# q and k read from their PSUM banks, the clamp on GpSimd, tokens split two tiles ahead, and the feed-forward over three banks, in a fused mixer and transformer kernel

## The chip, the cores and the metric

One core of one Trainium2 chip runs the whole program. The metric is the device time of one execution in microseconds (us); lower is better.

## The reference

The input is `x` of 8 sequences of 512 tokens with 128 channels. A Mamba-2 style mixer (`mixer_phase` in the kernel) comes first; the change does not touch it. Then come two layers, each on every sequence:

```python
h = shift_token(x)                       # second half of the channels is taken from the token before
q, k, v = split(h @ wqkv, 3)             # 8 heads of 64
q, k = l2norm(q) * qs, l2norm(k) * ksc   # t / clip(norm(t), 1e-12)
q, k = rotary_xpos(q, k)                 # x*cos*scale + rotate_half(x)*sin*scale, k with 1/scale
x = x + local_attention(q, k, v) @ wo    # windows of 64, each sees itself and the one before
h = layernorm(shift_token(x))
a, g = split(h @ w1 + b1, 2)             # 341 each
x = x + (a * gelu(g)) @ w2 + b2
```

## The kernel before

The layers run in `layers_phase`. A sequence `s` is four tiles `t` of 128 tokens, and all engines follow one written order per tile (`body`, unrolled for the first two and the last sequence of a layer, a loop for the others). Each engine works through its own list; semaphores (`has`) tie them together. A tile goes through a software pipeline four steps deep: in step `t`, `now` is the tile that is projected, `b1` the one before, whose scores are made, `b2` the one whose softmax is applied, and `b3` the one whose output is transposed.

TensorE, per step, in this order: project k, v and q (nine matmuls: tokens and weights are split into two float32r parts, `hT_parts` and `wqkv_parts`, and three products are summed); transpose q and k of `b1`; transpose the probabilities of `b2`; transpose the output of `b3`; PV of `b2`; scores of `b1`.

What the other engines do with a tile: ScalarE copies k and q from PSUM to `qk` and squares them to `sq` (`take`), copies v, makes the exponentials and empties the banks of the transposes. VectorE multiplies `qk` by the tables (`by_tables`: one cosine product of 512 columns and two sine products of 256 per q or k), sums the squares (`ssq`), clamps them (`ssq_c`), divides PV by its row sum (`o_tok`), and takes the maximum of the scores and subtracts it (`top`, `less`). GpSimd adds the two products (`qk_n`), raises the clamped sums to -0.5 (`rnorm`) and scales q and k by them; then TensorE may transpose them.

The feed-forward and the output projection of earlier sequences are cut into twelve pieces (`half`), put into numbered slots of the steps by `slots`: `wo`, `centre`, `var` and `rstd` (layer norm) for the sequence before, and `g0` to `g2`, `a0` to `a2`, `y` and `out` for the one before that. All share one PSUM bank, `psF`, so `f_bank` lets each piece begin only when its predecessor has been read. `tokens_of` on ScalarE and `rest_of_hT` on VectorE split the next sequence's tokens into two parts, in the last tile of the sequence before.

Names in the rows: `f_bank` is any PSUM bank of the layers; line 1029 is `product` (projections and feed-forward), 1112 and 1117 the q and k transposes, 1125 the probabilities', 1137 the output's, 1060 those of `out`, 1171 the scores, 1163 their mask.

## Time and profile before

| | before |
|---|---|
| median of 3 runs (lowest to highest) | 1152.8 us (1152.52 to 1154.03) |
| profiled execution: its time, its span | 1154.97 us, 1153.2 us |
| TensorE busy | 995.0 us (86%) |
| VectorE busy | 908.0 us (79%) |
| ScalarE busy | 756.0 us (66%) |
| GpSimd busy | 616.2 us (53%) |

The layers start at about 345 us of the span, and from the third sequence on each step repeats with a period of 46.0 to 46.2 us per sequence. A busy share over the whole span mixes the mixer, the steady part of the layers and their drain, so each is looked at by itself. A busy TensorE also holds time in which its pipeline fills. In the rows, PE is TensorE, PEld its weight load, DVE VectorE, ACT ScalarE and POOL GpSimd.

### The profile page before, as it was taken

Reading aid. Unit: us, or ns where it says so; the run is one execution under the profiler, and the core shown is the slowest. Engines: PE = TensorE matmul, PEld = TensorE weight load, DVE = VectorE, ACT = ScalarE, POOL = GpSimd, SP = SyncE. Lnnn points to the kernel's source line nnn. Section 1 sums busy time; section 2 is a strip of 40 time slices with the busy share of each in tenths; the row PEclk is TensorE's granted clock in tenths of the full one; section 3 lists DMA queues with packets and bytes.
Section 4 is the critical chain, followed back from the end, with each engine's and each line's share of the span. In section 5 each row is a group of like instructions: output and inputs, shape, how many; then the busy total and the mean of one; then the engine's idle time right before and its main releaser. Section 6 shows DMA issues by size and latency. Waiting matters only on the chain.

```text
span 1153.2 us, 30701 instructions
## 1 busy us (share of the span) xinstructions
PE 995.0 (86%) x10976; PEld 715.3 (62%) x10976; DVE 908.0 (79%) x1676; ACT 756.0 (66%) x1347; POOL 616.2 (53%) x440
## 2 busy tenths in 40 slices
PE   5988988998956678998988989989889899898866
PEld 2665666576644566666666666666666666676632
DVE  3577777767656989898898898988988989889731
ACT  4677667756714667677677686776776867767531
POOL 1432453244335765766666667666666676767500
PEclk9999999989986999999999999999999999999995
DMA  3300000000002010010110010101110101011000
GB/s 111 108 5 5 3 1 3 3 2 2 5 18 82 22 22 20 15 28 14 23 26 15 18 24 16 30 15 25 29 25 18 32 23 28 23 32 26 18 10 9
DMA packets 20941, 26.95 MB, mean 23 GB/s; under 512 B 3276, under 2 KB 13068, under 8 KB 20492
## 3 DMA queue, kind: packets, MB, share of 16 engines
q1 hardware_dynamic: 20876, 26.08, 9.0%
q8 instruction: 41, 0.67, 0.3%
q14 instruction: 24, 0.20, 0.1%
HBM read 8.28 MB, written 2.10 MB: 9 GB/s over the span
## 4 chain that ended last, share of the span: by engine, by line
PE 25%; DVE 17%; issue 15%; ACT 10%; POOL 2%; DVEq 1%; ACTq 0%; POOLq 0%
PE f_bank L1029 8%; PE f_bank L1039 5%; DVE f_by_cos L1460 3%; DVE f_ssq L1469 2%; PE f_bank L1125 2%; PE f_bank L1171 2%; DVE f_top L1508 2%; ACT f_probs L1269 2%; ACT L1269 1%; ACT L1241 1%; PE f_bank L1149 1%; ACT f_V_here L1262 1%; DVE f_by_sin L1465 1%; DVE f_by_sin L1464 1%; DVE f_o_tok L1495 1%
## 5 line engine op out<-in xcount | busy, mean ns | idle before, releaser
L1336 POOL TENSOR_TENSOR f_qk_n<-f_by_cos,f_by_sin 128x512 f32<-128x512 f32 x128 | 163.2, 1275 | 231.3 <-DVE f_by_sin L1465 183.3
L602 POOL TENSOR_SCALAR_AFFINE_SELECT m_AG<-m_AG 128x512 f32<-128x512 f32 x128 | 96.8, 779 | 179.7 <-DVE m_AG L764 179.7
L1340 POOL TENSOR_TENSOR f_rnorm<-f_ssq_c,f_half_neg 128x16 f32<-128x16 f32 x64 | 186.7, 2918 | 6.9
L1029 PE MATMUL f_bank<-f_wqkv_part,f_hT_part 128*128 128x512 f32 x576 | 152.1, 410 | 26.6 <-DVE f_hT_part L1382 23.8
L1460 DVE TENSOR_TENSOR f_by_cos<-f_qk,f_cos_t 128x512 f32<-128x512 f32 x128 | 133.4, 1042 | 12.8 <-ACT f_qk L1254 11.7
L1029 PEld LDWEIGHTS f_bank<-f_wqkv_part,f_hT_part 128*128 128x128 f32 x576 | 107.1, 193 | 58.1 <-issue 26.4
L1254 ACT ACTIVATE f_qk<-f_bank 128x512 f32<-128x512 f32 x128 | 76.1, 595 | 77.8 <-PE f_bank L1029 76.1
L764 DVE TENSOR_TENSOR m_AG<-m_G,m_decay 128x512 f32<-128x512 f32 x128 | 82.4, 685 | 56.2 <-PE m_G L432 42.5
L1344 POOL TENSOR_TENSOR f_qk_n<-f_qk_n,f_rnorm 128x1024 f32<-128x1024 f32 x64 | 121.9, 1905 | 6.9 <-POOL f_rnorm L1340 0.4
L1029 PE MATMUL f_bank<-f_h2n_part,f_w1s_part 128*128 128x512 f32 (+1 forms) x288 | 94.1, 437 | 22.6 <-ACT f_hid L1241 18.2
L1508 DVE TENSOR_REDUCE f_top<-f_bank 128x4 f32<-128x512 f32 x128 | 87.6, 684 | 28.1 <-PE f_bank L1171 27.6
L1510 DVE TENSOR_TENSOR f_less<-f_bank,f_top 128x512 f32<-128x512 f32 x128 | 88.5, 692 | 4.4
L432 PE MATMUL m_G<-m_CT,m_BT 64*128 64x128 f32 x1024 | 80.9, 301 | 10.5 <-DVE m_AG L764 10.3
L1278 ACT ACTIVATE f_PT<-f_bank 128x512 f32<-128x512 f32 x128 | 70.4, 611 | 27.5 <-PE f_bank L1125 27.4
L1469 DVE TENSOR_REDUCE f_ssq<-f_sq 128x8 f32<-128x512 f32 x128 | 86.5, 675 | 0.0
L432 PEld LDWEIGHTS m_G<-m_CT,m_BT 64*128 64x128 f32 x1024 | 68.7, 203 | 28.0 <-issue 27.3
L1269 ACT ACTIVATE f_probs<-f_less 128x512 f32<-128x512 f32 x128 | 76.1, 632 | 9.4 <-DVE f_less L1510 8.8
L1125 PE MATMUL f_bank<-const,f_probs 128*128 128x128 f32 x512 | 71.9, 283 | 8.8 <-ACT f_probs L1269 8.8
L1256 ACT ACTIVATE f_sq<-f_bank 128x512 f32<-128x512 f32 x128 | 76.3, 596 | 0.0
L547 ACT ACTIVATE m_decay<-m_diff 128x512 f32<-128x512 f32 x128 | 69.5, 600 | 9.9 <-PE m_diff L449 9.8
L1149 PE MATMUL f_bank<-f_V_prev,f_PT 128*64 128x65 f32 x1024 | 73.3, 225 | 0.4 <-issue 0.4
L1149 PE MATMUL f_bank<-f_V_here,f_PT 128*64 128x65 f32 x1024 | 73.3, 225 | 0.0
(163 smaller groups left out, 2318.3 us busy)
## 6 DMA issues: line engine op xcount, KB each, us to landing
f_V_prev<-f_V_here SPq DMA_DIRECT2D x112, 130.0 KB, 2.2
f_w<-wf SPq DMA_DIRECT2D x2, 1557.0 KB, 6.9
X<-x SPq DMA_DIRECT2D x8, 256.0 KB, 2.9
out<-X SPq DMA_DIRECT2D x8, 256.0 KB, 2.3
m_w_whole<-wm SPq DMA_DIRECT2D x1, 1096.0 KB, 7.1
const<-consts SPq DMA_DIRECT2D x1, 816.0 KB, 4.9
m_of_i<-m_cum_parts SPq DMA_DIRECT2D x48, 8.0 KB
m_of_j<-m_cum_parts SPq DMA_DIRECT2D x48, 8.0 KB
```

Of the source, the lines that this page charges most:

```text
L432: mm = pe.matmul(psG[e][:, cols], BT[r, p, cols], CT[r, p, cols], start=True, stop=True)
L602: pool.affine_select(ag, ag, pattern=[[0, NT], [1, P]], compare_op=ALU.is_ge, fill=0.0, base=0, channel_multiplier=-1).then_inc(causal_don ...
L1029: mm = pe.matmul(out, stationary(a), moving(b), start=(i == 0), stop=(i == 2))
L1125: mm = pe.transpose(psS[e][:, p * P:(p + 1) * P], probs[:, e * 4 + p, :], ident)
L1149: mm = pe.matmul(psV[e][r, p * (DH + 1):(p + 1) * (DH + 1)], PT[:, e * 4 + p, r], V[:, u, 2 * p + e, :], start=True, stop=True)
L1269: act.activation(probs[:, h, :], less[:, h, :], ACT.Exp).then_inc(probs_done[0], 1)
L1336: pool.tensor_tensor(qk_n[:, part], by_cos[:, part], by_sin[:, part], ALU.add).then_inc(rot_done[0], 1)
L1340: pool.tensor_tensor(rnorm[:, :], ssq_c[:, :], half_neg[:, :], ALU.pow).then_inc(rnorm_done[0], 1)
L1344: pool.tensor_tensor(heads, heads, rnorm[:, :].unsqueeze(2).broadcast_to([P, 2 * HEADS, DH]), ALU.mult).then_inc(unit_done[0], 1)
L1460: dve.tensor_tensor(c, x, cos_t[:, G[0], u, i, :].unsqueeze(1).broadcast_to([P, HEADS, DH]), ALU.mult).then_inc(cos_done[0], 1)
L1469: dve.tensor_reduce(ssq[:, i * HEADS:(i + 1) * HEADS], sq[:, i, :].rearrange("p (h d) -> p h d", d=DH), AX.X, ALU.add).then_inc(ssq_done[0 ...
L1508: dve.tensor_reduce(top[:, h], scores, AX.X, ALU.max).then_inc(top_done[0], 1)
```

## The change

The copies of k and q to `qk` go. k, q and v each keep a bank of their own (`psK`, `psQ`, `psV_oT`), VectorE's products read the first two directly after ScalarE's square, and write to `rot`, which has two buffers; GpSimd adds in place. The sums of squares come after both rotary halves, and the clamp moves from VectorE to GpSimd, with a no-operation in front. The transposes of q and k go to the banks that PV uses (`psU`, `psW`), the output's to v's bank. TensorE's order per step is now v, k, slot A, q, output transposes of `b3`, slot B, q and k transposes, probabilities, slot C, PV, scores. The feed-forward pieces use `psF`, `psK` or `psQ` by name; in the latter two a piece waits for the sine product of the tile in hand, and the next projection for the piece's reader. `out` moves from the third to the fourth tile, `y` and `wo` stay in the third. The tokens' first part is made in the second tile of the sequence before and the rest in the third, into a buffer of its own (`odd`), which makes the loop take two sequences at a time.

```diff
-        ps0, ps1, ps2, psF, psE, psO, psU, psW = (ps(f"f_bank{i}") for i in range(8))
+        psK, psQ, psV_oT, psF, psE, psO, psU, psW = (ps(f"f_bank{i}") for i in range(8))
         psS, psV = (psE, psO), (psU, psW)
...
-        f_order = {"wo": (x2_done, 1), "centre": (h2sq_done, 1), "var": (ve_done, 1), "rstd": (h2n_done, 1),
-                   "g0": (gelu_done, 1), "g1": (gelu_done, 2), "g2": (gelu_done, 3),
-                   "a0": (hid_done, 1), "a1": (hid_done, 2), "a2": (hid_done, 3), "y": (y_done, 1),
-                   "out": (out_done, 1)}
-        names = list(f_order)
+        names = ["wo", "centre", "var", "rstd", "g0", "g1", "g2", "a0", "a1", "a2", "y"]
+        f_bank = {name: psF for name in names}
+        f_bank.update(wo=psK, rstd=psK, g1=psK, a1=psK, g2=psQ, a2=psQ, out=psF)
...
-        slots = {(2, 3): ("wo", 1), (3, 1): ("centre", 1), (3, 2): ("var", 1), (3, 3): ("rstd", 1),
-                 (0, 2): ("g0", 2), (0, 3): ("g1", 2), (0, 4): ("g2", 2),
-                 (1, 1): ("a0", 2), (1, 2): ("a1", 2), (1, 3): ("a2", 2), (2, 1): ("y", 2), (2, 2): ("out", 2)}
-
-        def f_slot(l, s, t, n, do):
-            if (t, n) in slots:
-                name, back = slots[t, n]
+        slots = {(2, "C"): [("wo", 1)], (3, "A"): [("centre", 1)], (3, "B"): [("var", 1)],
+                 (3, "C"): [("rstd", 1), ("out", 2)], (0, "B"): [("g0", 2)], (0, "C"): [("g1", 2), ("g2", 2)],
+                 (1, "B"): [("a0", 2)], (1, "C"): [("a1", 2), ("a2", 2)], (2, "A"): [("y", 2)]}
+
+        def f_slot(l, s, t, at, do):
+            for name, back in slots.get((t, at), ()):
...
-                with eng.Fori(2, NB - 1) as s:
-                    body(l, s)
-                body(l, NB - 1)
+                with eng.Fori(2, NB - 2, 2) as s:
+                    body(l, s, 0)
+                    body(l, s + 1, 1)
...
-            def half(name, G):
-                bank = f_bank(pe, name, G)
+            def half(name, G, now):
+                bank = f_bank[name]
+                if now and bank is psK:
+                    has(pe, sin_done, now[0], 2 * now[1] + 1)
+                elif now and bank is psQ:
+                    has(pe, sin_done, now[0], 2 * now[1] + 2)
...
-                    pe.wait_ge(b1_done, 2 * (G[0] + 1))
+                    has(pe, hid_done, G, -1)
...
                     has(pe, h2n_rest_done, G)
+                    if name[0] == "a":
+                        has(pe, gelu_done, G, int(name[1]) + 1)
...
-                        if not b2:
-
-                            has(pe, sq_done, G, 2 * u - 1)
-                            has(pe, v_done, G, u)
-                        has(pe, tq_done, G, u - 1)
-                        project(ps0[:, :], 512).then_inc(k_full[0], 1)
-                        has(pe, tk_done, G, u - 1)
-                        project(ps1[:, :], 1024).then_inc(v_full[0], 1)
+                        has(pe, v_done, G, u)
                         has(pe, ot_done, G, u - 3)
-                        has(pe, sq_done, G, 2 * u)
-                        project(ps2[:, :], 0).then_inc(q_full[0], 1)
-                    f_slot(l, s, t, 1, half)
+                        project(psV_oT[:, :], 1024).then_inc(v_full[0], 1)
+                        has(pe, sin_done, G, 2 * u - 1)
...
+                        elif u == 3 and one:
+                            has(pe, x2_done, one)
+                        project(psK[:, :], 512).then_inc(k_full[0], 1)
+                    slot("A")
+                    if now:
+                        G, u = now
+                        has(pe, sin_done, G, 2 * u)
...
+                        project(psQ[:, :], 0).then_inc(q_full[0], 1)
...
+                        for p in range(4):
+                            mm = pe.transpose(psV_oT[:, p * P:(p + 1) * P], o_tok[:, p * P:(p + 1) * P], ident)
+                        mm.then_inc(ot_full[0], 1)
+                    slot("B")
...
-                        if now:
-                            has(pe, sq_done, G, 2 * (u + 1) + 1)
-                        else:
-                            has(pe, tk_done, G, u)
-                        for p in range(4):
-                            mm = pe.transpose(ps0[:, p * P:(p + 1) * P], qk_n[:, p * P:(p + 1) * P], ident)
-                        mm.then_inc(tq_full[0], 1)
-                        if now:
-                            has(pe, v_done, G, u + 2)
-                        for p in range(4):
-                            mm = pe.transpose(ps1[:, p * P:(p + 1) * P], qk_n[:, 512 + p * P:512 + (p + 1) * P], ident)
-                        mm.then_inc(tk_full[0], 1)
+                        if b3:
+                            has(pe, o_done, b3[0], 2 * b3[1] + 2)
+                        for half_of, bank, full in ((0, psU, tq_full), (1, psW, tk_full)):
+                            for p in range(4):
+                                at = half_of * 512 + p * P
+                                mm = pe.transpose(bank[:, p * P:(p + 1) * P], rot[:, u % 2, at:at + P], ident)
+                            mm.then_inc(full[0], 1)
...
-                    f_slot(l, s, t, 2, half)
-                    if b3:
...
-                        mm.then_inc(ot_full[0], 1)
+                    slot("C")
...
+                            if b1:
+                                has(pe, (tq_done, tk_done)[e], b1[0], b1[1] + 1)
...
-                        def take(half_of, bank, full):
-                            has(act, full, G, u + 1)
-                            has(act, sin_done, G, 2 * u - half_of)
-                            act.activation(qk[:, half_of, :], bank[:, :], ACT.Copy).then_inc(qk_done[0], 1)
-                            has(act, ssq_done, G, 3 * u - 1 - half_of)
-                            act.activation(sq[:, half_of, :], bank[:, :], ACT.Square).then_inc(sq_done[0], 1)
-
-                        take(1, ps0, k_full)
...
+                        act.activation(V_here[:, u, :, 0:DH], psV_oT[:, :].rearrange("p (h d) -> p h d", d=DH),
+                                       ACT.Copy).then_inc(v_done[0], 1)
+                        squares(1, psK, k_full, 1)
+                    f_slot(l, s, t, "A", half)
...
-                    f_slot(l, s, t, 1, half)
+                        exponential(0)
                     if now:
-                        take(0, ps2, q_full)
+                        squares(0, psQ, q_full, 2)
                     if b2:
+                        exponential(1)
+                    if b3:
...
                                        ACT.Copy).then_inc(tq_done[0], 1)
+                    if b2:
+                        take_scores_T(0)
...
-                    if t == NT - 1 and seq_back(l, s, -1):
-
-                        tokens_of(seq_back(l, s, -1))
-                    if b3:
...
-                    f_slot(l, s, t, 4, half)
+                    if b2:
+                        take_scores_T(1)
+                    if t == 1 and seq_back(l, s, -1):
+                        if seq_back(l, s, 1):
+                            has(act, q_full, seq_back(l, s, 1), NT)
+                        tokens_of(seq_back(l, s, -1), 1 - odd)
...
-                            has(pool, tk_full, G, u)
-                            pool.tensor_tensor(qk_n[:, part], by_cos[:, part], by_sin[:, part],
+                            pool.tensor_tensor(rot[:, u % 2, part], rot[:, u % 2, part], by_sin[:, part],
                                                ALU.add).then_inc(rot_done[0], 1)
...
+                        pool.nop(nofuse=True)
+                        pool.tensor_scalar(ssq_c[:, :], ssq[:, :], 1e-24, None, ALU.max).then_inc(clamp_done[0], 1)
+                        has(pool, clamp_done, G, u + 1)
...
-                        x = qk[:, i, :].rearrange("p (h d) -> p h d", d=DH)
...
+                        x = bank[:, :].rearrange("p (h d) -> p h d", d=DH)
+                        c = rot[:, u % 2, i * 512:(i + 1) * 512].rearrange("p (h d) -> p h d", d=DH)
...
-                        has(dve, qk_done, G, 2 * u + n)
+                        has(dve, sq_done, G, 2 * u + n)
+                        has(dve, turned, G, u - 1)
+                        dve.tensor_tensor(c, x, cos_t[:, G[0], u, i, :].unsqueeze(1).broadcast_to([P, HEADS, DH]), ALU.mult)
                         has(dve, rot_done, G, 2 * u + n - 2)
-                        dve.tensor_tensor(c, x, cos_t[:, G[0], u, i, :].unsqueeze(1).broadcast_to([P, HEADS, DH]),
-                                          ALU.mult).then_inc(cos_done[0], 1)
-                        if n == 2:
-                            f_slot(l, s, t, 2, half)
                         dve.tensor_tensor(sn[:, :, 0:32], x[:, :, 32:64], tabs[:, :, 0:32], ALU.mult)
                         dve.tensor_tensor(sn[:, :, 32:64], x[:, :, 0:32], tabs[:, :, 32:64],
                                           ALU.mult).then_inc(sin_done[0], 1)
...
+                    def sums_of_squares(i, n):
...
-                        by_tables(1, 1)
-                    f_slot(l, s, t, 1, half)
+                        by_tables(1, psK, tk_full, 1)
+                    f_slot(l, s, t, "B", half)
                     if now:
-                        by_tables(0, 2)
-                        G, u = now
-                        has(dve, ssq_done, G, 3 * u + 2)
-                        has(dve, rnorm_done, G, u)
-                        dve.tensor_scalar(ssq_c[:, :], ssq[:, :], 1e-24, None, ALU.max).then_inc(ssq_done[0], 1)
-                    else:
-                        f_slot(l, s, t, 2, half)
+                        by_tables(0, psQ, tq_full, 2)
+                    if t == 2 and seq_back(l, s, -1):
+                        rest_of_hT(seq_back(l, s, -1), 1 - odd)
+                    if now:
+                        sums_of_squares(1, 1)
+                        sums_of_squares(0, 2)
+                    f_slot(l, s, t, "A", half)
+                    f_slot(l, s, t, "C", half)
...
                                               ALU.mult).then_inc(o_done[0], 1)
-                    f_slot(l, s, t, 3, half)
-                    if t == NT - 1 and seq_back(l, s, -1):
-                        rest_of_hT(seq_back(l, s, -1))
+                    if t == NT - 1 and seq_back(l, s, 1):
+                        G = seq_back(l, s, 1)
+                        has(dve, h2n_first_done, G)
+                        dve.tensor_tensor(h2n_parts[1][:, :], h2n[:, :], h2n_parts[0][:, :].bitcast(F32),
+                                          ALU.subtract).then_inc(h2n_rest_done[0], 1)
```

## Rows read from the trace of the kernel before

**Rows 1.** Busy time of each engine in two steady sequences and the first one.
```profile
core 0: us, PE busy (x) PEld busy (x) DVE busy (x) ACT busy (x) POOL busy (x), PEclk, DMA share, GB/s
546.20:592.40 46.20, 41.95 (x440) 30.93 (x439) 40.71 (x79) 33.17 (x61) 30.57 (x18) 1.00 0.09 20
961.00:1007.00 46.00, 42.15 (x442) 31.13 (x441) 41.06 (x80) 32.97 (x60) 30.25 (x18) 1.00 0.11 26
372.00:420.00 48.00, 32.71 (x441) 26.74 (x439) 47.54 (x80) 32.65 (x62) 32.94 (x19) 0.99 0.12 27
```

**Rows 2.** TensorE's waits in four steady sequences (869 to 1053.2): total, times, longest.
```profile
PE f_bank L1029 <- DVE f_hT_part L1382: 6.7, 4, 1.7
...
PE f_bank L1029 <- ACT f_hid L1241: 4.3, 4, 1.1
...
PE f_bank L1125 <- ACT f_probs L1269: 2.6, 4, 0.7
...
PE f_bank L1163 <- ACT f_kT L1288: 0.8, 4, 0.2
```

**Rows 3.** The page's chain that ended last, by engine.
```profile
PE 25%; DVE 17%; issue 15%; ACT 10%; POOL 2%; DVEq 1%; ACTq 0%; POOLq 0%
```

**Rows 4.** TensorE in order of time, first tile of a sequence: start, length, instruction, [idle before].
```profile
995.27 2.34 PE L1029 MATMUL f_bank<-f_wqkv_part,f_hT_part 128*128 128x512 f32 x9 [1.69 <-DVE f_hT_part L1382]
...
999.43 0.95 PE L1029 MATMUL f_bank<-f_h2n_part,f_w1s_part 128*128 128x512 f32 x3
1000.21 0.60 PE L1137 MATMUL f_bank<-const,f_o_tok 128*128 128x128 f32 x4
...
1002.97 0.96 PE L1029 MATMUL f_bank<-f_h2n_part,f_w1s_part 128*128 128x512 f32 x3 [1.07 <-ACT f_hid L1241]
...
1006.12 1.31 PE L1029 MATMUL f_bank<-f_wqkv_part,f_hT_part 128*128 128x512 f32 x5
```

**Rows 5.** VectorE and GpSimd in order of time, same sequence.
```profile
972.67 0.69 DVE L1510 TENSOR_TENSOR f_less<-f_bank,f_top 128x512 f32<-128x512 f32 x1
973.28 1.43 DVE L1460 TENSOR_TENSOR f_by_cos<-f_qk,f_cos_t 128x512 f32<-128x512 f32 x1
...
998.41 0.69 DVE L1460 TENSOR_TENSOR f_by_cos<-f_qk,f_cos_t 128x512 f32<-128x512 f32 x1
...
1000.28 1.47 DVE L1460 TENSOR_TENSOR f_by_cos<-f_qk,f_cos_t 128x512 f32<-128x512 f32 x1
...
972.26 1.90 POOL L1344 TENSOR_TENSOR f_qk_n<-f_qk_n,f_rnorm 128x1024 f32<-128x1024 f32 x1
...
999.93 1.27 POOL L1336 TENSOR_TENSOR f_qk_n<-f_by_cos,f_by_sin 128x512 f32<-128x512 f32 x1 [2.60 <-DVE f_by_sin L1465]
...
1006.89 1.91 POOL L1344 TENSOR_TENSOR f_qk_n<-f_qk_n,f_rnorm 128x1024 f32<-128x1024 f32 x1
```

**Rows 6.** Groups by line, four steady sequences: busy, mean ns, idle before.
```profile
L1460 DVE TENSOR_TENSOR f_by_cos<-f_qk,f_cos_t 128x512 f32<-128x512 f32 x32 | 31.6, 986 | 3.7 <-ACT f_qk L1254 3.7
...
L1510 DVE TENSOR_TENSOR f_less<-f_bank,f_top 128x512 f32<-128x512 f32 x32 | 22.1, 692 | 1.1
...
L1254 ACT ACTIVATE f_qk<-f_bank 128x512 f32<-128x512 f32 x32 | 19.0, 594 | 17.8 <-PE f_bank L1029 17.5
...
L1482 DVE TENSOR_SCALAR f_ssq_c<-f_ssq 128x16 f32<-128x16 f32 x16 | 12.5, 780 | 1.9
...
L1241 ACT ACTIVATE f_hid<-f_bank,f_b1s 128x512 f32<-128x512 f32 x8 | 5.6, 699 | 0.0
...
L1241 ACT ACT_TABLE_LOAD x4 | 5.1, 1283 | 0.1
```

**Rows 7.** GpSimd's groups in the whole span, two of them.
```profile
L602 POOL TENSOR_SCALAR_AFFINE_SELECT m_AG<-m_AG 128x512 f32<-128x512 f32 x128 | 96.8, 779 | 179.7 <-DVE m_AG L764 179.7
...
L1313 POOL MEMSET f_half_neg<- 128x16 f32 x1 | 0.1, 112 | 3.3 <-POOLq L75 3.3
```

**Rows 8.** TensorE in the drain, in order of time.
```profile
1110.96 0.66 PE L1060 MATMUL f_bank<-const,f_y_last 128*128 128x128 f32 x4 [0.84 <-DVE f_y_last L1435]
...
1130.93 1.65 PE L1029 MATMUL f_bank<-f_h2n_part,f_w1s_part 128*128 128x512 f32 x3 [0.78 <-ACT f_hid L1241]
```

More of the change, by code:

```diff
@@ L918, in has @@
             eng.wait_ge(c[0], (l * NB + s + 1) * c[1] + (c[1] if k is None else k))
[L920 to L929 removed]
+        def f_wait(eng, name, G):
+            if name == "out":
+                has(eng, out_full, G)
+            else:
+                has(eng, f_full, G, names.index(name) + 1)
+            return f_bank[name]
         def place(l, n):
@@ L1075, in half, with body, slot, project @@
                     mm = product(bank[0:r, :], lambda a: w1s_parts[a][:, G[0], at:at + r], lambda b: h2n_parts[b][:, :])
-                mm.then_inc(f_full[0], 1)
-            def body(l, s):
+                mm.then_inc(out_full[0] if name == "out" else f_full[0], 1)
+            def body(l, s, odd):
+                two, one = seq_back(l, s, 2), seq_back(l, s, 1)
                 for t in range(NT):
                     now, b1, b2, b3 = (tile_back(l, s, t, k) for k in range(4))
+                    def slot(at):
+                        f_slot(l, s, t, at, lambda name, G: half(name, G, now))
+                    def project(out, at):
+                        return product(out, lambda a: hT_parts[a][:, odd, t * P:(t + 1) * P],
+                                       lambda b: wqkv_parts[b][:, l, at:at + 512])
                     if now:
@@ L1242, in half, with body, squares, exponential @@
                                    bias=b1s[0:r, G[0], 3 + c:4 + c]).then_inc(gelu_done[0], 1)
-            def body(l, s):
+            def body(l, s, odd):
                 for t in range(NT):
                     now, b1, b2, b3 = (tile_back(l, s, t, k) for k in range(4))
+                    def squares(half_of, bank, full, n):
+                        G, u = now
+                        has(act, full, G, u + 1)
+                        has(act, ssq_done, G, 2 * u + n - 2)
+                        act.activation(sq[:, half_of, :], bank[:, :], ACT.Square).then_inc(sq_done[0], 1)
+                    def exponential(e):
+                        G, u = b2
+                        h = slice(e * 4, e * 4 + 4)
+                        has(act, less_done, G, 2 * u + e + 1)
+                        has(act, pt_full, G, 2 * u + e - 1)
+                        act.activation(probs[:, h, :], less[:, h, :], ACT.Exp).then_inc(probs_done[0], 1)
```

153 lines of the change are left out of this document (72 added, 81 removed).

## The prediction

> **What bounds the kernel now.** I read the busy time by stretch first. In a steady sequence of the layers TensorE is busy for 42.15 of 46.0 us and VectorE for 41.06; ScalarE and GpSimd have a third of their time free [rows 1]. So two engines stand within 5 us of the period, and shaving one alone need not help. Then I read the waits over four sequences: what TensorE itself waits for is little and well named [rows 2]. Per sequence it is 1.7 us for the second part of the tokens, 1.1 us for a gelu that must empty the one feed-forward bank, 0.65 us for the first exponentials, 0.2 us for kT. With some tenths more at y and `wo` this is the 3.85 us by which the period exceeds TensorE's busy time. The page's chain agrees that no single engine is the bound: TensorE 25%, VectorE 17%, ScalarE 10% [rows 3]. Last I read one sequence in order of time. TensorE's row of the projections at 995.27 has the 1.69 us in front, the gate matmul at 1002.97 the 1.07 us [rows 4]. On VectorE the cosine product is uneven: 0.69 us at 998.41, but 1.43 and 1.47 us where GpSimd was in an elementwise instruction when it started; each time it ends about 0.55 us after that instruction does, so it waits for it. The subtraction `less` at 972.67, whose large operand lies in PSUM, runs beside the same GpSimd multiplication in 0.69 us [rows 5].
>
> Outside the steady part: in the first sequences, which have no feed-forward, VectorE is busy 47.54 of 48 us [rows 1], and in the drain the gate matmuls alternate with their gelus, 0.78 us of idle TensorE each time [rows 8].
>
> **The change, part by part.** The profiled execution took 1154.97 us, its span 1153.2; the median of the runs shown is 1152.8, 2.2 below the execution. Two layers of eight sequences pass; from the third on, 14 of them, each carries a whole feed-forward and takes 46.0 to 46.2 us.
>
> *TensorE.* Its matmuls stay the same in number and shape, so its busy time, 42.15 us, is the floor of a period. Tokens split two tiles earlier: ScalarE does its part at the end of tile 1, VectorE its two subtractions in tile 2, and the projection that needs them comes two tiles later, some 20 us. The 1.7 us go. Gates on three banks: g1 and g2 no longer wait for the gelu before them; they wait for the sine products of this tile, which are done by then (below). The 1.1 us go. What is late next is the gelu itself: K of tile 1 needs g1's. ScalarE does table load, g0 and g1 in 1.28 + 0.7 + 0.7 after its last copy [rows 6], about 2.7 us, while TensorE has the second half of PV, the scores and V, an estimated 2.6; and g2 runs before PV. I count nothing; uncovered it costs some tenths once a sequence. The output's transposes move to the fourth tile, and with them the wait for y goes.
>
> What stays or is new: the exponentials of tile 1 still come behind a table load (0.5 us, near its 0.65 now). In tile 3 the rstd matmuls now stand ahead of PV, so the chain var, VectorE's eps, GpSimd's power shows; GpSimd does the k addition first (1.28 us). I estimate 0.4 us from placing var and rstd in that order. Sum: 42.15 + 0.5 + 0.4 = 43.05 us for 46.1, or 3.0 per sequence; 14 sequences give **42 us**.
>
> *VectorE.* Per tile two cosine products go from 986 ns on average to that of a PSUM reader, 692 [rows 6]; the trace has none in this form, but `less` has the same size, engine and a PSUM operand. Upper bound: the locked 1.47 us; lower: nothing below 0.68, the undisturbed one. The clamp leaves (780 ns). Together 0.59 + 0.78 = 1.37 us a tile, 5.5 a sequence: 41.1 becomes 35.6. In the steady part this buys nothing itself, as TensorE's 42.15 is above it. In the first two sequences, where VectorE sets the pace, seven tiles at 1.37 would give 9.6; TensorE and the first tile's chain take part of it, and I take **7 us** (0 to 9.6).
>
> The Trainium skill speaks against PSUM operands here: "VectorE: DVE Perf Modes", in the section on the TRN2 errata, gives VectorE 120 fixed cycles with a PSUM source and 58 with an SBUF one, an estimated 65 ns more at 0.96 GHz on each rotary instruction. Rows 5 and 6 do not show it: 0.69 from either place. By the page the six products of a tile would be 0.39 us longer, VectorE's sequence 37.2 us, still under TensorE's, and the seven tiles of the first sequences would keep 2.7 us of what they are to give: the sum would be 1103.
>
> *ScalarE* loses eight copies of 594 ns per sequence [rows 6]. It wasn't the bound; the gain is that the rotary starts from the square instead. VectorE now reads after the square (the same bank), so the start is about the same.
>
> *GpSimd* gains the clamp. No row has it; the nearest of the same 128x16 is the memset, 112 ns, the upper bound the 128x512 select, 779 ns [rows 7]. By its size I take 0.2 us with its wait, four times a sequence, on a queue with 15 us free. But it stands in a chain that matters: scores, top and less, rotary, addition, clamp, power, scaling, and then the q and k transposes of the next tile. Now the scaling ends 10.4 us after the cosine product starts (998.41 to 1008.80, [rows 5]). After the change the sum of squares of k stands behind the q products (0.6 less) and the second cosine product isn't held (0.78 less), and the clamp adds 0.2: 9.2 us. The first cosine product starts 2.9 us after the scores (four instructions of 0.69). So the tile is ready 12.1 us after the scores. TensorE reaches its transposes one step of work (9.6 us: 995.27 to 1006.12 less its 1.28 us of waits, [rows 2, 4]) plus V, K, Q (2.3), the output transposes (0.5) and a0 (0.8, both from 999.43 and 1000.21) later: 13.2 [rows 4]. The chain is hidden by 1.1, by 0.5 with the clamp at 0.78. The sine products that K, Q and the feed-forward wait for end about 4.2 (k) and 5.5 (q) after the scores; TensorE asks for them after those and sixteen transposes (1.9, from 997.5 to 999.43), so at 5.5 for the k bank and 6.3 for the q bank; the next tile's projections come at 10. Hidden as well, by little where q is late.
>
> In tile 2 VectorE waits in slot C for `wo` with the output products, top and less queued behind it; these need PV and the scores, which TensorE puts after `wo` anyway, so nothing more is late.
>
> *Drain.* g0 to g2 and a0 to a2 of the last sequence run back to back instead of each behind its reader: five waits of 0.8 us go [rows 8], and `wo` no longer stands behind the last-but-one output's transposes, 1.3 us. **5.5 us.**
>
> Sum: 42 + 7 + 5.5 = 54.5 us; 1154.97 - 54.5 = 1100.5 for the profiled execution, 1098 against the median. I say **1100 us**.
>
> **The rivals.**
>
> *The GpSimd chain takes TensorE's wait.* Today the k addition also waits for the old transposes, and the scaling ends 13.5 us after the first projection starts (995.27 to 1008.80). If it stays that long, with 0.73 us for V in front, the transposes of a tile with short slots come at 14.3 instead of 13.2: 1.1 us in one or two tiles of four, some 1.7 per sequence, 24 us in all: 1124. For it: those 13.5 us are longer than the 10.85 from one tile's first projection to the next one's, so the chain ends close to its use even today. Against: the 1.4 us that leave VectorE's part of it. The price of new semaphore waits in TensorE's queue lands here too.
>
> *No change:* each removed wait reappears at the next of those engines, and the period stays 46: 1153. It needs VectorE to be the bound, at 41.06 busy of 46; but its load falls by 5.5.
>
> *Slower:* reading PSUM three times is dearer than rows show. If the rotary products cost what the locked one costs (1.45 for 512, an estimated 0.75 for 256), each rotary of a bank rises by 1.4 us, eight times 1.4 is 11.2 us a sequence: VectorE needs 46.8 and, as it holds the banks, TensorE stands behind it. With ordinary waits, 47.5 a period: 1155 + 14 x 1.4, about 1175. It decides from 0.42 us more on each of 24 products. Against it: 0.69 for `less`.
>
> **How the numbers follow.** Forecast (1085 to 1113) 0.58; GpSimd chain or other new waits (1113 to 1132) 0.22; still lower than 1085, where even the exponentials' and rstd's waits vanish, 0.06; between 1132 and a small gain, 0.02; no change 0.04; slower 0.08. The range leaves out below 1085 and above 1132, 0.20: 1085 to 1132. Faster by over 0.2% (what a measurement of this kernel can tell from no change) 0.88, within it 0.04, slower 0.08.
>
> **What would show it.** TensorE's waits for the token rest and for gelu gone, its busy time per sequence 42 with a period of 43; cosine products at 0.69 with no long ones; VectorE 35 to 36 per sequence; GpSimd's clamp at 0.1 to 0.3; gates 1.6 us apart in the drain. Wrong if TensorE waits for `f_rot` transposes over 1 us a sequence, for sine products at the gates, or if the cosine rows come out over 0.9.

## The result, and the profile after

The changed kernel takes 1074.74 us (median of four runs, 1073.12 to 1076.68); beside it the kernel before took 1152.66 (1151.21 to 1154.03). The ratio is 0.9325, interval 0.9305 to 0.9345. The time lies 10 us below the predicted range: the direction was right, the size was not. The profiled execution took 1074.18 us, its span 1072.3, which is 80.9 less than before.

VectorE's residual addition of `wo` (L1441 after, L1417 before) marks every sequence once, so the span splits between its 16 starts. The columns give each stretch before, after and the difference (us):

| stretch | before | after | difference |
|---|---|---|---|
| start to the first q/k/V projection | 351.0 | 348.1 | -2.9 |
| to the first `wo` addition | 72.7 | 66.3 | -6.4 |
| to the second | 51.1 | 45.1 | -6.0 |
| 13 steady intervals | 600.1 | 551.2 | -48.9 |
| last interval | 41.6 | 35.5 | -6.1 |
| last addition to the end | 36.7 | 26.2 | -10.5 |

A steady interval is 41.2 to 41.8 us instead of 45.8 to 46.4, but two of the 13 are 47.78 and 47.34, where their neighbours in the same layer are 41.4 and 41.8: something new costs 12.0 us there. The 2.9 ahead of the layers is no effect of the change: the kernel before with its loop written out, run later, starts its first projection at 348.26, and over all traces of this study that start lies between 346.1 and 351.2.

Busy time of each engine in the same columns as [rows 1]: an early sequence, and two steady intervals.

```profile
372.00:420.00 48.00, 40.33 (x485) 31.64 (x485) 41.29 (x83) 29.12 (x54) 37.46 (x25) 0.96 0.11 24
560.40:601.77 41.37, 40.83 (x439) 30.92 (x439) 36.46 (x75) 29.73 (x52) 31.86 (x22) 1.00 0.11 24
898.14:939.93 41.79, 41.26 (x443) 31.30 (x443) 36.94 (x76) 29.74 (x52) 31.86 (x22) 1.00 0.13 30
```

TensorE is busy for all but half a microsecond of a period. The same number of recorded matmuls has 40.83 and 41.26 us of busy time where [rows 1] has 41.95 and 42.15. All TensorE's waits in four sequences (560.4 to 725.77), against [rows 2]:

```profile
PE f_bank L1148 <- ACT f_probs L1271: 1.3, 4, 0.3
PE f_bank L1050 <- POOL f_rstd L1342: 0.9, 4, 0.2
```

The waits for the tokens, the gelu and kT are gone; exponentials and the reciprocal root stay, 0.33 and 0.23 us a sequence. The groups on which the prediction had put a price, same stretch, against [rows 6]:

```profile
L1538 DVE TENSOR_TENSOR f_less<-f_bank,f_top 128x512 f32<-128x512 f32 x32 | 22.1, 692 | 1.1
L1484 DVE TENSOR_TENSOR f_rot<-f_bank,f_cos_t 128x512 f32<-128x512 f32 x32 | 21.9, 685 | 5.4 <-ACT f_sq L1264 5.4
L1406 DVE TENSOR_TENSOR f_hT_part<-XT,f_hT_part 64x511 fp32r<-64x511 f32 x4 | 6.7, 1669 | 0.1
L1361 POOL TENSOR_SCALAR f_ssq_c<-f_ssq 128x16 f32<-128x16 f32 x16 | 4.0, 253 | 8.3 <-DVE f_ssq L1494 8.2
```

The cosine product from PSUM takes 685 ns, every time; the clamp on GpSimd 253. The second token subtraction, whose operands lie in SBUF, takes 1.67 us at its new place, where it took 0.69 before: it is held, that is, it started while GpSimd was adding and ended 0.55 us after that addition.

TensorE in order of time, the jump back of the loop in the first layer:

```profile
511.57 1.04 PE L1184 MATMUL f_bank<-f_kT,f_qT 64*64 64x128 f32 x32
516.80 4.20 PE L1022 MATMUL f_bank<-f_wqkv_part,f_hT_part 128*128 128x512 f32 x9 [4.19 <-issue]
```

This is the long interval: at a sequence's first projection TensorE stands still for 4.19 us with nothing to wait for that the profile shows (it calls that "issue"), and the nine projections after it take 4.20 instead of the 2.35 they take at 898.07. The second layer has the same stall at 854.64, 3.84 us. The two stalls are 8.0 of the 12.0 us. The rest came with a lower granted clock: it fell while TensorE stood still, and the nine projections ran at 0.50, the lower of the clock's two levels. (In the second layer it fell just behind the stall.)

```profile
516.80:521.00 4.20, 4.20 (x10) 3.23 (x11) 0.41 (x1) 1.71 (x3) 0.00 (x0) 0.50 0.16 34
```

Last the drain, against [rows 8], and its granted clock (the last columns of these views are clock, DMA share, GB/s):

```profile
1057.94 5.73 PE L1022 MATMUL f_bank<-f_h2n_part,f_w1s_part 128*128 128x512 f32 x18 [1.38 <-DVE f_h2n_part L1527]
1064.52 2.84 PE L1064 MATMUL f_bank<-f_hid,f_w 128*128 128x512 f32 x6 [0.84 <-DVE f_hid L1452]
```

```profile
1057.90:1064.50 6.60, 5.73 (x18) 4.04 (x18) 2.13 (x3) 2.56 (x4) 0.00 (x0) 0.78 0.16 42
1057.94:1060.82 2.88, 2.88 (x7) 2.23 (x8) 0.00 (x0) 1.15 (x2) 0.00 (x0) 0.50 0.35 95
1060.82:1063.67 2.85, 2.85 (x13) 1.80 (x11) 1.34 (x2) 1.37 (x2) 0.00 (x0) 1.00 0.01 2
```

The 18 gate and value matmuls run as one stretch. Its mean granted clock of 0.78 is a mixture: the lower level, 0.50, up to 1060.82 and the upper one from there on. Before, the same 18 took from 1128.5 to 1143.1 with a gap after each three, at the lower level throughout, and the six of `y` took 5.10 us where they now take 2.84:

```profile
1128.50:1143.10 14.60, 9.71 (x18) 4.57 (x18) 2.25 (x3) 2.56 (x4) 0.00 (x0) 0.50 0.00 0
1143.19 5.10 PE L1065 MATMUL f_bank<-f_hid,f_w 128*128 128x512 f32 x6 [0.93 <-DVE f_hid L1428]
```

### The profile page after: what moved, and what is told of

It reads as the page before. It is cut to its first block, busy times and chain, and to the rows that moved or that the text cites. A ratio compares the mean times of both kernels' runs of the same rounds, so it can differ in the third digit from the quotient of the medians.

```text
span 1072.3 us, 30139 instructions
## 1 busy us (share of the span) xinstructions
PE 971.7 (91%) x10976; PEld 712.9 (66%) x10976; DVE 827.1 (77%) x1612; ACT 700.4 (65%) x1219; POOL 635.8 (59%) x504
## 4 chain that ended last, share of the span: by engine, by line
PE 36%; POOL 12%; issue 10%; DVE 8%; ACT 3%; POOLq 0%; DVEq 0%; ACTq 0%
PE f_bank L1022 14%; POOL f_rnorm L1364 5%; PE f_bank L1163 5%; PE f_bank L1184 4%; PE f_bank L1064 4%; POOL f_rot L1368 3%; PE f_bank L1148 2%; POOL f_rot L1356 2%; PE f_bank L1140 2%; DVE f_hT_part L1406 2%; PE f_bank L1050 2%; DVE f_ssq L1494 2%; PE f_bank L1176 1%; POOL f_rstd L1342 1%; ACT f_sq L1264 1%
## 5 line engine op out<-in xcount | busy, mean ns | idle before, releaser
L1356 POOL TENSOR_TENSOR f_rot<-f_rot,f_by_sin 128x512 f32<-128x512 f32 x128 | 169.0, 1325 | 129.6 <-DVE f_by_sin L1487 129.4
L1022 PE MATMUL f_bank<-f_wqkv_part,f_hT_part 128*128 128x512 f32 x576 | 172.7, 438 | 10.9 <-issue 10.9
L1368 POOL TENSOR_TENSOR f_rot<-f_rot,f_rnorm 128x1024 f32<-128x1024 f32 x64 | 121.8, 1903 | 9.2
L1484 DVE TENSOR_TENSOR f_rot<-f_bank,f_cos_t 128x512 f32<-128x512 f32 x128 | 87.7, 685 | 32.4 <-ACT f_sq L1264 29.9
L1277 ACT ACTIVATE f_V_here<-f_bank 128x512 f32<-128x512 f32 x64 | 38.3, 599 | 90.9 <-PE f_bank L1022 90.9
L1022 PE MATMUL f_bank<-f_h2n_part,f_w1s_part 128*128 128x512 f32 (+1 forms) x288 | 84.0, 420 | 3.4 <-DVE f_b1s L1417 1.8
L1163 PEld LDWEIGHTS f_bank<-f_V_prev,f_PT 128*64 128x64 f32 x1024 | 65.0, 138 | 29.2 <-issue 26.8
L1494 DVE TENSOR_REDUCE f_ssq<-f_sq 128x8 f32<-128x512 f32 x128 | 81.5, 679 | 0.5
L1140 PE MATMUL f_bank<-const,f_rot 128*128 128x128 f32 x512 | 69.2, 279 | 12.9 <-POOL f_rot L1368 12.7
L1297 ACT ACTIVATE f_PT<-f_bank 128x512 f32<-128x512 f32 x128 | 77.9, 610 | 3.0 <-PE f_bank L1148 2.4
```

The costliest lines, as they stand in the source:

```text
L1022: mm = pe.matmul(out, stationary(a), moving(b), start=(i == 0), stop=(i == 2))
L1140: mm = pe.transpose(bank[:, p * P:(p + 1) * P], rot[:, u % 2, at:at + P], ident)
L1163: mm = pe.matmul(psV[e][r, p * (DH + 1):(p + 1) * (DH + 1)], PT[:, e * 4 + p, r], V[:, u, 2 * p + e, :], start=True, stop=True)
L1356: pool.tensor_tensor(rot[:, u % 2, part], rot[:, u % 2, part], by_sin[:, part], ALU.add).then_inc(rot_done[0], 1)
L1368: pool.tensor_tensor(heads, heads, rnorm[:, :].unsqueeze(2).broadcast_to([P, 2 * HEADS, DH]), ALU.mult).then_inc(unit_done[0], 1)
L1494: dve.tensor_reduce(ssq[:, i * HEADS:(i + 1) * HEADS], sq[:, i, :].rearrange("p (h d) -> p h d", d=DH), AX.X, ALU.add).then_inc(ssq_done[0 ...
```

## Experiments

Theory A: the jump back costs the 12.0 us, and the gain itself is TensorE's removed waits, one by one, as predicted. Against it stood three rivals for where the gain comes from: no single part, the VectorE reads from PSUM, the GpSimd chain. Most of the kernels below have the loop over sequences written out, so that the jump is out of the way. "x over y" below is a difference of medians. Beside these kernels the kernel before had medians from 1152.2 to 1154.3, so a difference of 2 us can be chance.

**The loop written out.**

```
-                with eng.Fori(2, NB - 2, 2) as s:
-                    body(l, s, 0)
-                    body(l, s + 1, 1)
-                body(l, NB - 2, 0)
-                body(l, NB - 1, 1)
+                for s in range(2, NB):
+                    body(l, s, s % 2)
```

In the kernel after: 

> The changed kernel with the loop over sequences written out, nothing else. Two of its steady sequences were 47.8 and 47.3 us between the residuals of wo instead of 41.4 and 41.8, both where the loop jumps back for the first time, with TensorE idle for 4 us and waiting for nothing that the profile shows. Theory A, the jump of a loop body of two sequences causes it: 2 x 6 us go, about 1062.5, and no interval is over 42.5. Rival, the stall belongs to that place in the sequence of instructions whatever the loop: it stays, about 1075.

Measured 1063.66 us, ratio 0.9223 (0.9208 to 0.9238), 11 below the kernel after; the thirteen steady intervals are all 41.2 to 41.8. In the kernel before, whose loop body is one sequence: 

> The kernel before with its loop over sequences written out, nothing else. Its trace shows no idle stretch at the loop's jump, so theory A (the jump costs only where the body is two sequences long) expects 1150 to 1155 us. If every jump costs a little that the rows hide, it falls by 5 to 15 us.

Measured 1152.88, ratio 1.0004 (0.9988 to 1.0019): no change. And the kernel before with a loop body of two sequences (`Fori(2, NB - 2, 2)`, one jump a layer): 

> The kernel before with a loop body of two sequences and one jump back in each layer, as the kernel after has it, nothing else. If a body of that length costs 6.2 us at each jump back, whatever the kernel, the time rises by 12 us over the kernel before's, 1161 to 1168. Rival: the stall belongs to the kernel after, or TensorE's slack in the kernel before swallows it: 1150 to 1157.

Measured 1159.35, 6.8 us more, between the two. Two intervals are longer, 49.4 and 48.5 for 46.0, so the stall is there: at the first place (480 to 545) and at the second (860 to 930) TensorE stands with "issue" in front.

```profile
PE f_bank L1031 <- issue: 4.1, 1, 4.1
PE f_bank L1031 <- issue: 3.2, 1, 3.2
```

So a jump over a body of two sequences stalls TensorE in either kernel. The stalls are nearly as long as in the kernel after, 7.2 us for 8.0; the kernel before has other waits there already, the 1.7 us for the tokens among them, and loses about half as much.

**The tokens split late again** (in the written-out kernel after; ScalarE's part and VectorE's subtractions back in the fourth tile).

```
-                    if t == 1 and seq_back(l, s, -1):
+                    if t == NT - 1 and seq_back(l, s, -1):
...
-                    if t == 2 and seq_back(l, s, -1):
-                        rest_of_hT(seq_back(l, s, -1), 1 - odd)
...
+                    if t == NT - 1 and seq_back(l, s, -1):
+                        rest_of_hT(seq_back(l, s, -1), 1 - odd)
```

> The unrolled changed kernel with the tokens split in the fourth tile again (ScalarE at the end of its list of that tile, VectorE before top and less). Theory A, TensorE sets the pace and each wait taken from it pays in full: the wait for the token rest is back, 1.5 to 2.5 us in each of 15 sequences, with a period of 43 to 44 us; 25 to 38 us over the unrolled kernel. Rival B, VectorE's load set the pace before and its relief is the gain: VectorE does the same work, so the period stays within 0.5 us and the time within 8 us of the unrolled kernel.

Measured 1087.82, 24.2 over the written-out kernel, just under theory A's 25. That 1.7 us in 14 sequences would give the same is chance: the interval after the first `wo` addition grows by 3.7 us, a period of the first layer by 1.2 and one of the second by 2.9 (41.8 to 44.65). The waits in the first layer (545.38 to 715.71, four sequences) show the tokens with 1.0 us; in the second the exponentials wait again as well.

```profile
PE f_bank L1019 <- DVE f_hT_part L1403: 4.0, 4, 1.0
```

**The copies of q and k back** (VectorE reads them; the bank is free after the square; two pairs of buffers share their room).

```
+                        has(act, sin_done, G, 2 * u + n - 2)
+                        act.activation(qk[:, half_of, :], bank[:, :], ACT.Copy).then_inc(qk_done[0], 1)
...
-                        x = bank[:, :].rearrange("p (h d) -> p h d", d=DH)
+                        x = qk[:, i, :].rearrange("p (h d) -> p h d", d=DH)
```

> The unrolled changed kernel with ScalarE's copies of q and k to SBUF again and VectorE's products reading those; two scratch buffers share memory with others to make room. Theory A: cosine products that meet GpSimd's additions are held again (mean near 0.9 to 1.0 us), VectorE is busy for 38 to 39 us a sequence, but TensorE at 41.3 still sets the pace: the period rises by 0 to 0.7 us, 0 to 10 us in all, some of it in the first sequences. Rival B, VectorE's relief is the gain: 2 us a sequence or more, over 28 us.

Measured 1117.6, 54 over the written-out kernel and far above theory A's bound; rival B's number came in. The period is 44.4. Cosine products and TensorE's waits in four sequences (563.45 to 741.51):

```profile
L1484 DVE TENSOR_TENSOR f_rot<-f_qk,f_cos_t 128x512 f32<-128x512 f32 x32 | 37.2, 1164 | 1.1 <-ACT f_qk L1262 1.1
```

```profile
PE f_bank L1048 <- POOL f_rstd L1342: 6.4, 4, 1.8
PE f_bank L1138 <- POOL f_rot L1368: 2.8, 4, 0.7
PE f_bank L1146 <- ACT f_probs L1271: 2.3, 4, 0.6
```

VectorE and GpSimd in order of time show how the 1.8 us arise:

```profile
611.15 1.91 POOL L1368 TENSOR_TENSOR f_rot<-f_rot,f_rnorm 128x1024 f32<-128x1024 f32 x1
...
614.35 1.72 POOL L1356 TENSOR_TENSOR f_rot<-f_rot,f_by_sin 128x512 f32<-128x512 f32 x1 [1.29 <-DVE f_by_sin L1487]
616.04 1.20 POOL L1342 TENSOR_TENSOR f_rstd<-f_var_eps,f_half_neg 128x4 f32<-128x4 f32 x1
```

```profile
612.25 1.35 DVE L1484 TENSOR_TENSOR f_rot<-f_qk,f_cos_t 128x512 f32<-128x512 f32 x1
...
614.19 0.15 DVE L1444 TENSOR_SCALAR f_var_eps<-f_bank 128x4 f32<-128x4 f32 x1
...
614.86 1.50 DVE L1486 TENSOR_TENSOR f_by_sin<-f_qk,f_sin_t 128x256 f32<-128x256 f32 x1
```

The cosine product starts while GpSimd multiplies and ends 0.54 us after it; the k sine products and eps come behind it in VectorE's queue. GpSimd's list has the k addition ahead of the power for the root: the addition can start only at 614.35, overlaps the q sine product of 614.86, takes 1.72 us for 1.27, and the power begins at 616.04. The addition in turn holds that sine product (1.50 us for 0.41). To part ScalarE's time from this hold, the copies were made, but read by nobody:

```
+                        act.activation(qk[:, half_of, :], bank[:, :], ACT.Copy)
```

> The written-out kernel after, in which ScalarE copies every q and k half to SBUF ahead of its square, as in the kernel with the copies, but nobody reads the copy: VectorE's products read the PSUM banks. Theory D (the 54 us of the copies came from the SBUF products, which GpSimd's additions and multiplications hold, 1.10 us where a product from PSUM takes 0.68): the time returns to within 12 us of the written-out kernel's 1063.7, the cosine row is 0.68 us again and TensorE waits under 0.3 us per sequence for the reciprocal root. Rival E (the copies cost by ScalarE's time, 8 x 0.59 us a sequence ahead of the squares): it stays above 1100 us.

Measured 1091.21, 27.5 over the written-out kernel: neither theory, half of each. The cosine row is 686 ns again and the wait for the root is gone; what stays (552.25 to 724.5, four sequences) is ScalarE's own lateness:

```profile
PE f_bank L1146 <- ACT f_probs L1270: 5.0, 8, 0.8
```

So of 54 us some 27 are eight copies in front of squares and exponentials, and 26 the hold on the products. This split is by subtraction: in this kernel VectorE's products start after copy and square, with the copies read after the copy alone, so ScalarE's part may be smaller and the hold's larger. A control for the shared buffers: 

> The written-out kernel after with the two pairs of buffers shared that the kernels with copies share for room (the normalised residual with its square, the last layer's result with the tables), nothing else. No row waits for them: 1060 to 1067. If sharing is what costs in the kernels with copies, it is 1075 or more.

Measured 1064.75: they cost nothing.

**Copies and late tokens together.** 

> The written-out kernel with the copies (1117.6) and, beside them, the tokens split in the fourth tile again. Theory F (the early split gains only where VectorE has room; with the copies it lost 24 us in the kernel before, so it loses in this order too): faster than with the copies alone, 1092 to 1110. Rival G (in the kernel before it was the place in the order that lost; here TensorE waits for the late tokens again, 24 us as without the copies): 1132 to 1146.

Measured 1127.8, 10.2 over the copies alone: both theories missed. In the first layer the period doesn't move (44.5 for 44.4), so there the early split is worth nothing once the copies are back. In the second layer two intervals are 1.4 to 1.6 us longer; the last three of it are 3.2 to 4.4 longer, and each of them holds a stretch at the lower clock (0.51 from 998.3 to 1001.7, for one).

Four written-out kernels (1063.7, 1087.8, 1117.6 and 1127.8) give both changes with and without the other. The early split is worth 10 us beside the copies and 24 beside the bank reads; the bank reads are worth 40 us with late tokens and 54 with early ones. With both undone, 1127.8 is still 25 below the kernel before written out: that is what the order, the banks, `out`'s place and the clamp bring together. No run parts the first three. In the traces 18 of the 25 lie in the last interval and the drain.

**Early tokens alone, in the kernel before** (written out; two buffers, split at the places of the change; the two pairs of shared buffers as above).

```
-                    if t == NT - 1 and seq_back(l, s, -1):
-                        tokens_of(seq_back(l, s, -1))
...
+                    if t == 1 and seq_back(l, s, -1):
+                        if seq_back(l, s, 1):
+                            has(act, q_full, seq_back(l, s, 1), NT)
+                        tokens_of(seq_back(l, s, -1))
...
-                    if t == NT - 1 and seq_back(l, s, -1):
+                    if t == 2 and seq_back(l, s, -1):
                         rest_of_hT(seq_back(l, s, -1))
```

> The kernel before with its loop written out and its tokens split two tiles ahead into two buffers, nothing else of the change. If the waits of TensorE for the split are worth what they show in the rows (1.7 us in each of 14 sequences), the time falls by 24 us to about 1130; if VectorE or GpSimd is what sets the period before, the time falls by less than 8 us and another wait grows by as much.

Measured 1176.65, ratio 1.0221 (1.0199 to 1.0244): 24 us slower. Both theories had it falling. A period is 47.6 for 46.1 where the granted clock is 1.00 (714.17 to 904.59); earlier, from 480 to 680, it is 48.0 at a granted clock of 0.95, so a small part of the 24 is the clock. The wait for the tokens is gone, and this stands in its place (same four sequences):

```profile
PE f_bank L1124 <- ACT f_probs L1268: 6.5, 12, 0.7
PE f_bank L1111 <- POOL f_qk_n L1344: 6.4, 4, 1.6
```

The exponentials are late because they wait for VectorE's `less`, in the same sequences:

```profile
ACT f_probs L1268 <- DVE f_less L1510: 9.3, 12, 1.5
```

In order of time, VectorE's split, then TensorE's transposes of the next tile:

```profile
905.20 0.67 DVE L1381 TENSOR_TENSOR f_hT_part<-XT,f_hT_part 64x512 fp32r<-64x512 f32 x1
905.89 2.30 DVE L1382 TENSOR_TENSOR f_hT_part<-XT,f_hT_part 64x511 fp32r<-64x511 f32 x1
908.22 0.69 DVE L1508 TENSOR_REDUCE f_top<-f_bank 128x4 f32<-128x512 f32 x1
```

```profile
921.76 0.66 PE L1111 MATMUL f_bank<-const,f_qk_n 128*128 128x128 f32 x4 [1.59 <-POOL f_qk_n L1344]
```

The split, 3 us with its hold, pushes back `top` and `less` and with them the exponentials, then rotary, GpSimd's chain and so the transposes. That chain had hardly any slack in the kernel before, as its trace shows: GpSimd's scaling ends at 1006.89 + 1.91 = 1008.80 [rows 5], and TensorE uses it 0.13 us later, after 0.15 at the tile before. At the other two tiles of a sequence it is 0.45 and 1.45.

```profile
997.49 0.66 PE L1112 MATMUL f_bank<-const,f_qk_n 128*128 128x128 f32 x4
...
1008.93 0.65 PE L1112 MATMUL f_bank<-const,f_qk_n 128*128 128x128 f32 x4
```

**The clamp.** Back on VectorE in the written-out kernel after (four lines, its wait for the power with it): 

> The unrolled changed kernel with the clamp on VectorE again, behind the sums of squares. Theory A: VectorE gains 0.7 us a tile with a wait for GpSimd's addition, under TensorE's pace: 0 to 5 us. Rival B: 3 us a sequence, about 40 us. Rival C, GpSimd's chain to the transposes set the pace in the changed kernel: the clamp leaves it and the time falls by 2 to 6 us.

Measured 1060.23, ratio 0.9192 (0.9177 to 0.9208), 3.4 below the written-out kernel, with the same periods (41.34 and 41.77): the steady part doesn't see the clamp, and it is the fastest kernel of the study. Theory A had a rise. Rival C's number came in, but not its mechanism, as the period would have fallen; the two traces differ by only 1.0 us, and that in the drain. What the 3.4 is stays open, but moving the clamp to GpSimd brought no gain. The other way round, on GpSimd in the kernel before: 

> The kernel before with its loop written out (1152.9) and the clamp on GpSimd, nothing else. Theory H (in the kernel before VectorE sets the pace together with TensorE, so what leaves VectorE counts although TensorE is busier): the clamp's 0.8 to 0.87 us a tile, 3.3 us a sequence, come back at least in part, 1115 to 1143. Rival I (TensorE's own waits set the period, VectorE's relief buys nothing in the steady part, as the prediction had it): 1149 to 1156.

Measured 1151.51, ratio 0.9996: theory H missed. VectorE is relieved, but TensorE's waits only change their names (659.41 to 843.32, four sequences):

```profile
PE f_bank L1111 <- POOL f_qk_n L1347: 4.3, 8, 0.9
PE f_bank L1028 <- DVE f_hT_part L1385: 3.4, 4, 0.9
```

The tokens' 6.7 us of [rows 2] are halved, and the chain takes them. With the early tokens as well: 

> The kernel before with its loop written out, the clamp on GpSimd and the tokens split two tiles ahead. Theory H: with VectorE relieved the early split no longer loses 24 us; it stands within 8 us of the clamp alone, or gains. Rival I: it loses 24 us against the clamp alone as it did without it.

Measured 1191.99, ratio 1.0348 (1.0318 to 1.0379): 40 us over the clamp alone, more than either theory had. In the first four steady intervals a period is 48.1 for 45.9; from 824 to 1152 the granted clock is 0.95 and the intervals are up to 50.2. Taking 0.8 us a tile from VectorE does not save the early split. As the clamp then stands in GpSimd's chain, this is no clean test of VectorE's load.

**One bank for the feed-forward again**, every piece waiting for the reader of the one before it, in the new order.

```
-        f_bank.update(wo=psK, rstd=psK, g1=psK, a1=psK, g2=psQ, a2=psQ, out=psF)
+        f_bank.update(out=psF)
...
+                elif name == "g1":
+                    has(pe, gelu_done, G, 1)
```

> The written-out kernel after with all pieces of the feed-forward in one bank again, each waiting for the engine that reads the piece before it, in the places of the new order. If three banks matter, TensorE waits again for the engines that read the one bank, a microsecond or more at several pieces of each sequence: 20 to 80 us over the written-out kernel's 1063.7. Rival: the pieces lie far enough apart in the order already and the time stays within 8 us.

Measured 1307.74, ratio 1.1344: 244 us over the written-out kernel, three times the upper end. Four sequences (589.72 to 821.43) have:

```profile
PE f_bank L1046 <- DVE XT L1458: 16.5, 4, 4.1
PE f_bank L1019 <- ACT f_hid L1252: 16.3, 8, 3.3
```

`y`'s reader holds up the next sequence's `wo`, and the gelu of one gate the next gate, twice a sequence; the granted clock is 0.90 in the same stretch. The new order can't be had without the banks. What the banks would bring in the old order wasn't tried.

## Why the prediction was too high

*"Its busy time, 42.15 us, is the floor of a period"*: this step failed. Busy time of TensorE isn't fixed by its matmuls. Over four first-layer sequences of 1754 to 1764 recorded matmuls, all at a granted clock of 1.00, it was 162.97 us in the written-out kernel, 164.06 with late tokens, 166.09 with the unread copies, 165.74 with the copies read, and 167.87 before: 40.7 to 42 a sequence, least where TensorE waits least.

```profile
546.20:730.80 184.60, 167.87 (x1755) 123.82 (x1754) 163.50 (x313) 132.86 (x242) 122.33 (x69) 1.00 0.09 21
540.05:705.45 165.40, 162.97 (x1758) 123.58 (x1756) 145.47 (x298) 118.89 (x208) 127.34 (x85) 1.00 0.11 24
```

The first of these is the kernel before, the second the written-out kernel after. A stretch that ends in a wait includes the modelled end of its last matmul, which in a closed stream lies under the next. The traces fit this: in these windows TensorE's work breaks off 28 times before and 12 times in the written-out kernel. The last matmul of each such stretch, counted from its start to its modelled end, makes 7.6 and 3.3 us in all; without them busy time is 160.2 and 159.7 (158.1 to 160.6 in the other three). So of the 4.6 us that a period fell, 0.9 to 1.1 came from busy time, for which the prediction had nothing; the waits left are 0.55 and not 0.9. The sum of 43.05 met 41.33 and 41.79. In 14 intervals that is 67.0 us gross for the predicted 42, and 55.0 net of the jumps.

*"The 1.7 us go", "The 1.1 us go", and "In the steady part this buys nothing itself"* of VectorE's relief: the waits went, but crediting each wait to the edit that bears its name failed. In the kernel before the tokens' wait, taken away alone, came back larger as waits for the exponentials and for the GpSimd chain. The prediction had that chain as a rival ("the chain ends close to its use even today") and treated it as a danger of the change; in two tiles of four it was already within 0.15 us of its use before. In the new order what made room was what the sum had at nothing in the steady part: q and k read from the bank, worth 54 us there (some 27 by ScalarE, 26 by VectorE's held products). In the old order the bank reads were not tried. The parts don't add: late tokens 24, copies 54, one bank 244 when undone, against a change of 78 in all.

*The jump back* was in none of the steps: 12.0 us lost in the two intervals, 11 by experiment, of which 8.0 are the stalls and the rest came with the lower clock behind them. Without it the kernel would have missed the range by more.

*Fill:* the term was 7 (0 to 9.6); the two intervals up to the second addition gave 12.4. The prediction let nothing of it come from ScalarE. With the copies back the same two intervals are 15.5 us longer than in the written-out kernel, with the unread copies 5.7. VectorE's busy time falls from 47.54 in 48 us to 41.29, and TensorE is busy for 40.33 us, 7.6 more than in [rows 1].

*Drain:* 5.5 predicted, 10.5 measured. The five waits of 0.8 did go; the rest is the clock. Eighteen matmuls have 5.73 us of busy time for 9.71, and `y`'s six 2.84 for 5.10, because the granted clock rose to its upper level while the stream without gaps ran, where before it stayed at the lower one. The prediction took the matmuls at the duration they had between waits.

*Right:* the cosine product, 692 predicted, 685 measured. The Trainium skill's "VectorE: DVE Perf Modes" (section on the TRN2 errata: 120 fixed cycles with a PSUM source, 58 with SBUF) would have it an estimated 65 ns longer than from SBUF. This trace doesn't show that: the products of the kernel before that start beside no GpSimd instruction take 685 ns (median) from SBUF as well. The clamp, 0.2 predicted, 0.25 measured, and hidden. Exponentials and root stay, smaller, at 0.33 and 0.23 for 0.5 and 0.4. VectorE's busy time per period, 35.6 predicted, is 36.5 to 36.9, 1.0 of it the held subtraction, which was costed at its old 0.69. The rival "slower by PSUM reads" is excluded by the cosine row. The GpSimd chain as TensorE's new wait is absent in the kernel after, but not by the room of 1.1 us that the prediction worked out. In one tile of each sequence the transposes start 0.06 us after the scaling ends:

```profile
570.66 1.90 POOL L1368 TENSOR_TENSOR f_rot<-f_rot,f_rnorm 128x1024 f32<-128x1024 f32 x1
572.62 1.09 PE L1140 MATMUL f_bank<-const,f_rot 128*128 128x128 f32 x8
```

At the other tiles it is 0.3, 1.3 and 1.9 us. With the clamp back on VectorE it is 0.15 to 0.20 at that tile, at the same period, so this chain does not set the pace.

## What to carry to other kernels

A wait with a name is what came last there, not what its removal brings: look how long before its use each other input was ready, and count on the next one where that is a tenth of a microsecond. Take TensorE's busy time beside waits as an upper bound, as part of it vanishes with them, and look at the granted clock beside it. When a loop body grows, look for "issue" at its jump.

## What the runs showed of the hardware

- A VectorE product of 512 columns with both operands in SBUF that starts while GpSimd adds or multiplies ends 0.55 us after that instruction (0.545 to 0.552 in 68 products of the kernel before; 1.16 us on average in the kernel with the copies); a sine product of 256 columns ends 0.28 after it. With one operand in PSUM it took 0.68 to 0.69 beside the same instructions (77 products of the kernel after). GpSimd's power over 16 columns did not hold: in the kernel before, 26 token subtractions, both operands in SBUF, started beside one and took 0.67 to 0.69. The hold reaches GpSimd too: its addition took 1.72 us for 1.27 beside a held sine product.
- The jump back of a two-sequence body stalls TensorE for 3.2 to 4.2 us (four jumps in two kernels); the granted clock falls in the stall or just behind it, and the nine projections after the first stall of the kernel after take 4.20 us at 0.50 for 2.35. A one-sequence body showed nothing of it. The instruction queue's packets went from 41 to 76 in the kernel after, but to 70 in the written-out one as well, so they don't tell why.
- In the drain the same 18 matmuls had a granted clock of 0.50 with gaps of 0.8 us between threes; without gaps it rose from 0.50 to 1.00 while they ran, 0.78 in the mean.
